# Score matmuls on sixteen 32x32 tiles, attends on 64x32 tiles and re-ordered queues in a graph-attention kernel

## The chip, the cores and the metric

One core of a Trainium2 chip. The time is the device time of one execution in microseconds (us); the median over the runs of a version counts, and a profile of one execution shows where it goes. The engines are TensorE (PE, its weight loads PEld), VectorE (DVE), ScalarE (ACT), GpSimd (POOL) and SyncE (SP), whose queue issues all transfers here.

## The reference

Two directions of graph attention over 32 batch elements of 128 nodes with 512 features, 16 heads of 32, keys from the first 20 nodes only:

```python
q_exp = where(x.sum(-1) == 0, 0, cond)                     # 32 x 128 x 512
self_feat = concat([x, q_exp]) @ W_self.T + b_self
output = self_feat
for d in range(2):
    A = adj if d == 0 else swapaxes(adj, 1, 2)             # 11 edge labels
    A = A[:, :, :20, :]
    kv = self_feat[:, :20]
    aff = (self_feat @ Wq[d].T + bq[d]) . (kv @ Wk[d].T + bk[d]) / sqrt(32)   # per head
    aff = where(A.sum(-1) > 0, aff, -9e15) + (A @ w_bias + b_bias)
    w = softmax(aff)
    output += (w @ kv) @ Wout[d, head].T + bout[d]
return x + relu(output)
```

## The kernel before, in words

Features lie on the partitions, tokens along the free dimension. Products that need fp32 are made of three matmuls of a high and a low part (`three_pass`, L319): ScalarE rounds (`*_hi`), VectorE or GpSimd subtracts (`*_lo`). The work has these stages, and each engine has its own order of work written out by hand; semaphores tie them.

**Start.** SyncE loads x of the key tokens in four chunks and W_self in four row chunks, alternately (L241), then cond, its weights, the second half of the key tokens in one transfer, six small tensors, and the key, value and query weights (32 tiles of 128x512 through ten staging slots). `kv_main(h, o)` (L333) makes the self features of the key tokens, half h, output chunk o, from all four row chunks; `kv_sums` marks rows that are zero, `kv_cond` adds the condition's part. ScalarE copies each result out of PSUM twice (`kv_out`, L543) and VectorE subtracts (`kv_low`, L711).

**Keys and values.** 16 key blocks (L385) into kT, then 10 value blocks (L393), written through v_out to v_dram (L269), so that `load_values` (L219) can bring the values of a group back as block matrices v_bd in 8 transfers with rows of 128 bytes.

**Groups.** Eight groups of four batch elements. A pass g of the main loop (L479) makes the scores and attends of group g, and the self features and queries of n = g+1. For TensorE: `scores` of four elements (each 32 fp32 matmuls of a 32-row, 20-column tile with 128 columns, written to two PSUM banks; a fp32 matmul is two instructions), `self_features` (four blocks, L417), `queries` (eight blocks, L428) with the attends between them. `scores` sends head pair hp from row tile j to column tile j xor 2*(hp%2), so eight of the sixteen tiles are in use. `attend` (L458) is 8 fp32 matmuls of 128x64 tiles, in two column tiles, into bank 7. `self_features` and `queries` share three PSUM banks in a ring (MAIN, `main_bank`, L156).

The chain of an element (g,b): scores, VectorE `turn_scores` (32x32 transposes, L774), GpSimd `add_comb` (mask and bias, L963), VectorE `top` (maximum, L777), GpSimd `shift` (L974), ScalarE `exponent` (L600), VectorE `total` and `invert` (L782, L787), GpSimd `normalise` (L981), VectorE `turn_weights` (L792), attend, VectorE `add_heads` (L802: out_ps plus self features) and `result` (L808: max with 0, plus x_res), SyncE `store` (L236). Three s buffers and two w buffers rotate.

For the next group: ScalarE `fill_kv` (L570) copies the key tokens' features into sf (twice), `self_out` (L581) writes each self block twice, VectorE `self_low` (L761) subtracts, GpSimd `kv_low` (L958) and `x_low`, `x_fold` (L937, L943) do the same for x. VectorE makes mask and bias of group n+1 from the adjacency (`edge_count`, `edge_weight`, `edge_bias`, L719 to L741) in two halves k, in one buffer adj_sb. `load_adj` (L201) waits until the half before has been reduced; `spread_comb` (L206) spreads the result in four transfers.

SyncE's order in a pass (L290): store (g-1,3), x_res of (g,0) and (g,1), adjacency half 0, store (g,0), x_res (g,2), x_raw of n+2, comb half 0, adjacency half 1, store (g,1), x_res (g,3), comb half 1, store (g,2), values of n. Before storing, it waits for `result`; before loading x_res, for the store from the same buffer.

**Last group.** Its queries are made in two halves of 256 tokens (L150), with scores and attends between them.

## Time and profile before

| | us |
|---|---|
| median of 3 runs | 450.83 |
| lowest, highest | 450.67, 453.25 |
| the profiled execution | 452.71 |
| its span in the trace | 450.4 |
| TensorE busy in the span | 420.2 |
| VectorE, GpSimd, ScalarE busy | 305.7, 219.9, 174.9 |

The profile is of one execution; its span runs from the first to the last recorded instruction or transfer, and 2.3 us of the execution's own time lie outside. An engine's busy time counts where it executes, also if a shared port slows it.

### The profile page before, as it was taken

Reading aid. Unit: us, or ns where it says so; the run is one execution under the profiler, and the core shown is the slowest. Engines: PE = TensorE matmul, PEld = TensorE weight load, DVE = VectorE, ACT = ScalarE, POOL = GpSimd, SP = SyncE. Lnnn points to the kernel's source line nnn. Section 1 sums busy time; section 2 is a strip of 40 time slices with the busy share of each in tenths; the row PEclk is TensorE's granted clock in tenths of the full one; section 3 lists DMA queues with packets and bytes.
Section 4 is the critical chain, followed back from the end, with each engine's and each line's share of the span. In section 5 each row is a group of like instructions: output and inputs, shape, how many; then the busy total and the mean of one; then the engine's idle time right before and its main releaser. Section 6 shows DMA issues by size and latency. Waiting matters only on the chain.

```text
span 450.4 us, 10095 instructions
## 1 busy us (share of the span) xinstructions
PE 420.2 (93%) x4284; PEld 356.8 (79%) x4284; DVE 305.7 (68%) x385; ACT 174.9 (39%) x277; POOL 219.9 (49%) x171
## 2 busy tenths in 40 slices
PE   4999999999999999998999899989999999999933
PEld 3889988888798778877877787878777877899932
DVE  2171364431278976987797789778966896686885
ACT  4376280653334314523442353135323432443310
POOL 5500037131467806860695268527833681474652
PEclk9999999999999999999999999999998999999995
DMA  8670365541311335232524243434332313412322
GB/s 279 210 239 2 115 213 165 154 115 45 88 49 41 95 93 165 87 85 61 163 87 110 72 125 91 110 76 118 125 95 58 116 47 95 107 57 66 81 94 90
DMA packets 58891, 48.27 MB, mean 107 GB/s; under 512 B 29664, under 2 KB 44512, under 8 KB 58848
## 3 DMA queue, kind: packets, MB, share of 16 engines
q1 hardware_dynamic: 58848, 47.65, 36.7%
q8 instruction: 33, 0.54, 0.5%
q14 instruction: 10, 0.08, 0.1%
HBM read 35.31 MB, written 11.01 MB: 103 GB/s over the span
## 4 chain that ended last, share of the span: by engine, by line
PE 62%; DVE 20%; DMA 6%; issue 4%; SPq 3%; ACT 2%; POOL 2%; ACTq 0%; POOLq 0%
PE psum L323 17%; PE psum L324 16%; PE psum L325 16%; PE psum L454 7%; DMA adj_sb<-in_adj_dram 5%; PE psum L469 4%; DVE adj_sb L727 4%; DVE wT L799 3%; DVE t_red L785 3%; SPq L212 3%; DVE x_res L813 2%; DVE s L774 2%; DVE t_red L780 2%; PE psum L426 1%; DVE count L722 1%
## 5 line engine op out<-in xcount | busy, mean ns | idle before, releaser
L323 PE MATMUL psum<-sf_hi,wq_hi 128*128 128x512 f32 (+1 forms) x288 | 110.0, 382 | 0.9 <-DVE sf_lo L763 0.9
L324 PE MATMUL psum<-sf_lo,wq_hi 128*128 128x512 f32 (+1 forms) x288 | 105.6, 367 | 0.0
L325 PE MATMUL psum<-sf_hi,wq_lo 128*128 128x512 f32 (+1 forms) x288 | 105.4, 366 | 0.0
L597 ACT ACTIVATE qT<-psum,bq_c 128x512 f32<-128x512 f32 (+1 forms) x72 | 46.2, 642 | 128.2 <-PE psum L325 127.7
L940 POOL TENSOR_TENSOR x_lo<-x_raw,x_hi 128x864 fp32r<-128x864 f32 x16 | 33.0, 2061 | 73.9 <-ACT x_hi L568 73.9
L323 PEld LDWEIGHTS psum<-sf_hi,wq_hi 128*128 128x128 f32 x288 | 54.3, 188 | 14.7 <-issue 4.0
L324 PEld LDWEIGHTS psum<-sf_lo,wq_hi 128*128 128x128 f32 x288 | 54.3, 189 | 9.0 <-issue 1.0
L325 PEld LDWEIGHTS psum<-sf_hi,wq_lo 128*128 128x128 f32 x288 | 54.3, 189 | 9.1
L969 POOL TENSOR_TENSOR s<-s,comb 128x640 f32<-128x640 f32 x32 | 49.8, 1559 | 18.5 <-DVE s L774 17.9
L986 POOL TENSOR_TENSOR w<-s,t_red 128x640 f32<-128x640 f32 x32 | 43.8, 1372 | 19.9 <-DVE t_red L790 19.9
L469 PE MATMUL psum<-wT,v_bd 128*64 128x128 f32 x512 | 37.4, 291 | 16.6 <-DVE sf L806 9.2
L469 PEld LDWEIGHTS psum<-wT,v_bd 128*64 128x64 f32 x512 | 29.4, 143 | 26.1 <-issue 16.8
L323 PE MATMUL psum<-x_hi,wv_hi 128*128 128x432 f32 x128 | 47.8, 374 | 0.0
L325 PE MATMUL psum<-x_hi,wv_lo 128*128 128x432 f32 x128 | 45.8, 358 | 0.0
L324 PE MATMUL psum<-x_lo,wv_hi 128*128 128x432 f32 x128 | 45.8, 358 | 0.0
L977 POOL TENSOR_TENSOR s<-s,t_red 128x640 f32<-128x640 f32 x32 | 41.4, 1304 | 8.3 <-DVE t_red L780 8.3
L960 POOL TENSOR_TENSOR sf_lo<-sf,sf_hi 128x320 fp32r<-128x320 f32 x8 | 7.0, 875 | 76.5 <-ACT sf_hi L579 76.5
L774 DVE STREAM_TRANSPOSE s<-psum 128x1024 f32<-128x1024 f32 x32 | 39.6, 1240 | 6.1 <-PE psum L454 5.9
L722 DVE TENSOR_REDUCE count<-adj_sb 128x80 f32<-128x880 int32 x16 | 17.0, 1061 | 37.8 <-DMA adj_sb<-in_adj_dram 37.8
L799 DVE STREAM_TRANSPOSE wT<-w 128x1024 f32<-128x1024 f32 x32 | 39.5, 1234 | 1.6 <-POOL w L986 0.9
L780 DVE TENSOR_REDUCE t_red<-s 128x32 f32<-128x640 f32 x32 | 25.3, 790 | 21.0 <-POOL s L969 20.8
L454 PE MATMUL psum<-qT,kT 32*20 32x128 f32 x2048 | 35.0, 274 | 1.3 <-ACT qT L597 1.3
(84 smaller groups left out, 752.5 us busy)
## 6 DMA issues: line engine op xcount, KB each, us to landing
x_res<-in_xT_dram SPq DMA_DIRECT2D x32, 256.0 KB, 2.7
out_dram<-x_res SPq DMA_DIRECT2D x32, 256.0 KB, 2.3
adj_sb<-in_adj_dram SPq DMA_DIRECT2D x16, 440.0 KB, 4.0
x_raw<-in_xrT_dram SPq DMA_DIRECT2D x16, 432.0 KB, 3.8
v_dram<-v_out SPq DMA_DIRECT2D x10, 256.0 KB, 2.3
v_bd<-v_dram SPq DMA_DIRECT2D x64, 40.0 KB
stage<-in_WkT_dram SPq DMA_DIRECT2D x8, 256.0 KB, 4.7
stage<-in_WoT_dram SPq DMA_DIRECT2D x8, 256.0 KB, 5.8
```

The costliest lines, as they stand in the source:

```text
L323: nc.tensor.matmul(ps, a_hi(c), b_hi(c), start=(c == 0), stop=False)
L324: nc.tensor.matmul(ps, a_hi(c), b_lo(c), start=False, stop=False)
L325: mm = nc.tensor.matmul(ps, a_lo(c), b_hi(c), start=False, stop=(close and c == FC - 1))
L454: mm = nc.tensor.matmul(aff[b % 2][to:to + M, hp % 2, cols], kT[j * MP:(j + 1) * MP, hp, i * M:(i + 1) * M], qT[j * MP:(j + 1) * MP, hp, b ...
L469: mm = nc.tensor.matmul(out_ps[rows, hp // 2 * N:(hp // 2 + 1) * N], v_bd[:, b, hp, :], wT[i % 2][:, hp % 2 * (HP // 2) + hp // 2, :], sta ...
L597: nc.scalar.activation(qT[:, hp, toks], main_bank(("query", g, o))[:, 0:toks.stop - toks.start], ACT.Identity, bias=bq_c[:, hp:hp + 1]).th ...
L774: nc.vector.transpose(s[i % 3][:].rearrange("p a m -> p (a m)"), aff[b % 2].rearrange("p a n -> p (a n)")).then_inc(s_done, 1)
L780: nc.vector.tensor_reduce(t_red[i % 3][:], s[i % 3][:, :, 0:M], AX_X, ALU.max).then_inc(s_maxed, 1)
L799: nc.vector.transpose(wT[i % 2][:].rearrange("p h n -> p (h n)"), w[i % 2][:].rearrange("p a m -> p (a m)")).then_inc(wt_done, 1)
L969: nc.gpsimd.tensor_tensor(view, view, comb[g % 2][:, b, :].rearrange("p (q m) -> p q m", q=NB).unsqueeze(1).broadcast_to([P, HP, NB, M]), ...
L977: nc.gpsimd.tensor_tensor(s[i % 3][:, :, 0:M], s[i % 3][:, :, 0:M], t_red[i % 3][:].unsqueeze(2).broadcast_to([P, HP * NB, M]), ALU.subtra ...
L986: nc.gpsimd.tensor_tensor(w[i % 2][:, :, 0:M], s[i % 3][:, :, 0:M], t_red[i % 3][:].unsqueeze(2).broadcast_to([P, HP * NB, M]), ALU.mult). ...
```

## The change

- `scores(g, b)` now makes two elements, b and b+1, in one block (b = 0 and 2): matmul (hp, j, k) goes from row tile j to column tile j xor flip(hp, b+k), so that all sixteen 32x32 tiles are used, into four banks (banks 0 to 3; each element's aff is one pair of banks, reused by the next pair after `turn_scores`).
- `attend` splits each contraction in two halves of 64 rows: 16 fp32 matmuls on 64x32 tiles, half into a ring bank ("heads") and half into bank 7. `add_heads` adds the two in two instructions. The ring is banks 6, 4, 5 and holds the heads too.
- v_bd becomes two buffers without zero blocks, loaded one group ahead in four transfers with 1 KB rows; v_out is stored in two transfers per block.
- A second adjacency buffer; `load_adj` waits for its own buffer and runs a group ahead.
- The relu moves to ScalarE (`clamp`), the addition of x to GpSimd (`result`); from element 26 of 32 on both stay with VectorE.
- Start: twelve dummy matmuls; W_self in output chunks, key tokens in more pieces; `kv_keep` on VectorE, `kv_round` on ScalarE, `kv_part` on GpSimd in place of `kv_out` and `kv_low`.
- All queues are re-ordered. The core of the diff:

```diff
-        aff = [psum[:, 3:5, :], psum[:, 5:7, :]]
+        aff = [psum[:, 0:2, :], psum[:, 2:4, :]]
+        RING = (6, 4, 5)
+        def flip(hp, b):
+            return 2 * (hp // 2 % 2) + b % 2
+        def head_slot(hp):
+            return hp // 2 % 2 * (HP // 2) + hp // 4 * 2 + hp % 2
...
             def load_adj(g, k):
-                if g * 2 + k > 0:
-                    sp.wait_ge(adj_step, (g * 2 + k - 1) * 5 + 3)
+                if g > 0:
+                    sp.wait_ge(adj_step, ((g - 1) * 2 + k) * 5 + 3)
+                elif k == 1:
+                    sp.wait_ge(key_mm, NKEY)
...
             for g in range(G):
                 n = g + 1
...
                     store(g - 1, 3)
                     load_res(g, 0)
                     load_res(g, 1)
-                if n + 1 < G:
-                    load_adj(n + 1, 0)
+                    if n < G:
+                        load_values(n)
                 store(g, 0)
                 load_res(g, 2)
...
                     load_raw(n + 2, 0)
                     load_raw(n + 2, 1)
...
                     spread_comb(n + 1, 0)
-                    load_adj(n + 1, 1)
+                if n + 2 < G:
+                    load_adj(n + 2, 0)
                 store(g, 1)
                 load_res(g, 3)
...
                     spread_comb(n + 1, 1)
+                if n + 2 < G:
+                    load_adj(n + 2, 1)
                 store(g, 2)
-                if n < G:
-                    load_values(n)
...
+            for _ in range(WARM):
+                nc.tensor.matmul(bank[7][:, 0:P], ones[:], ones[:], start=True, stop=True)
+            for o in range(FC):
+                pe.wait_ge(w_split, split_index(WV) + o + 1)
+                kv_main(0, o, first_half if o == 0 else None)
...
-                for hp in range(HP):
-                    cols = slice(hp // 2 * N, (hp // 2 + 1) * N)
-                    for j in range(4):
-                        to = (j ^ (hp % 2 * 2)) * MP
-                        mm = nc.tensor.matmul(aff[b % 2][to:to + M, hp % 2, cols], kT[j * MP:(j + 1) * MP, hp, i * M:(i + 1) * M],
-                                              qT[j * MP:(j + 1) * MP, hp, b * N:(b + 1) * N], start=True, stop=True)
-                mm.then_inc(aff_done, 1)
+                for r in range(4):
+                    for f in range(2):
+                        hp = r // 2 * 4 + f * 2 + r % 2
+                        cols = slice(r * N, (r + 1) * N)
+                        for k in range(2):
+                            for j in range(4):
+                                to = (j ^ flip(hp, b + k)) * MP
+                                mm = nc.tensor.matmul(
+                                    aff[k][to:to + M, f, cols], kT[j * MP:(j + 1) * MP, hp, (i + k) * M:(i + k + 1) * M],
+                                    qT[j * MP:(j + 1) * MP, hp, (b + k) * N:(b + k + 1) * N], start=True, stop=True)
+                mm.then_inc(aff_done, 2)
...
                 for hp in range(HP):
-                    rows = slice(hp % 2 * 2 * DH, (hp % 2 + 1) * 2 * DH)
-                    mm = nc.tensor.matmul(out_ps[rows, hp // 2 * N:(hp // 2 + 1) * N], v_bd[:, b, hp, :],
-                                          wT[i % 2][:, hp % 2 * (HP // 2) + hp // 2, :], start=True, stop=True)
+                    f = hp // 2 % 2
+                    for e in range(2):
+                        rows, to = slice((e ^ f) * 2 * MP, ((e ^ f) + 1) * 2 * MP), (hp % 2 * 2 + e) * DH
+                        mm = nc.tensor.matmul((out_ps if f else own)[to:to + DH, hp // 4 * N:(hp // 4 + 1) * N],
+                                              v_bd[g % 2][rows, b, hp, :], wT[i % 2][rows, head_slot(hp), :],
+                                              start=True, stop=True)
...
+            def clamp(g, b):
+                i = g * GB + b
+                act.wait_ge(sf_added, i + 1)
+                own = sf[g % 2][:, :, b, :]
+                nc.scalar.activation(own, own, ACT.Relu).then_inc(sf_clamped, 1)
...
             def add_heads(g, b):
+                own = sf[g % 2][:, :, b, :].rearrange("p (c q) n -> p q c n", q=2)
+                first = main_bank(("heads", g, b))[:, 0:2 * N].rearrange("p (c n) -> p c n", c=2)
+                nc.vector.tensor_tensor(own[:, 0], first, own[:, 0], ALU.add)
+                second = out_ps[:, 0:2 * N].rearrange("p (c n) -> p c n", c=2)
+                nc.vector.tensor_tensor(own[:, 1], second, own[:, 1], ALU.add).then_inc(sf_added, 1)
...
+            def result(g, b):
+                i = g * GB + b
+                pool.wait_ge(sf_clamped, i + 1)
+                pool.wait_ge(xres_full[b % 2], (i // 2 + 1) * 16)
+                nc.gpsimd.tensor_tensor(x_res[:, b % 2], sf[g % 2][:, :, b, :], x_res[:, b % 2], ALU.add
+                                        ).then_inc(result_done, 1)
```

The order of a pass g > 0 afterwards (n = g+1, n+1 < G), per engine:

- TensorE: self(n,0); scores (g,0) and (g,1); self(n,1..3); sums(n+1); scores (g,2) and (g,3); queries(n,0..1); attend(g,0); queries 2, 3; attend 1; queries 4 to 6; attend 2; query 7; attend 3.
- ScalarE: clamp(g-1,3); round_self(n,0); fill_kv(n); keep_self(n,0); self_out 1, 2; exponent 0; self_out 3; exponent 1; round_x twice; query_out 0, 1; clamp 0; exponent 2; query_out 2, 3; exponent 3; clamp 1; query_out 4 to 6; clamp 2; query_out 7.
- VectorE: add_heads(g-1,3); turn_scores 0; self_low(n,0), which also waits for keep_self; turn_scores 1; top 0; self_low 1; top 1; self_low 2, 3; mark; total 0; invert 0; total 1; turn_scores 2; turn_weights 0; invert 1; turn_scores 3; top 2; add_heads 0; turn_weights 1; total 2; invert 2; top 3; edge_count 0; edge_weight 0; add_heads 1; turn_weights 2; edge_bias 0; total 3; invert 3; edge_count 1; add_heads 2; turn_weights 3; edge_weight 1; edge_bias 1.
- GpSimd: result(g-1,3); kv_low(n); add_comb 0, 1; shift 0, 1; normalise 0; x_low 0; add_comb 2; normalise 1; shift 2; result 0; add_comb 3; normalise 2; shift 3; x_low 1; result 1; x_fold 0; normalise 3; x_fold 1; result 2.

## Rows read from the trace of the kernel before

**Rows 1.** The page, engines and its clock row.
```profile
PE 420.2 (93%) x4284; PEld 356.8 (79%) x4284; DVE 305.7 (68%) x385; ACT 174.9 (39%) x277; POOL 219.9 (49%) x171
...
PEclk9999999999999999999999999999998999999995
```

**Rows 2.** TensorE's timeline, score blocks (L454) and an attend (L469): start us, us, what.
```profile
122.56 0.40 PE L454 MATMUL psum<-qT,kT 32*20 32x128 f32 x10 [0.78 <-ACT qT L597]
...
252.39 1.13 PE L454 MATMUL psum<-qT,kT 32*20 32x128 f32 x64
...
258.75 1.13 PE L454 MATMUL psum<-qT,kT 32*20 32x128 f32 x64
...
265.10 2.01 PE L454 MATMUL psum<-qT,kT 32*20 32x128 f32 x128
267.03 1.09 PE L469 MATMUL psum<-wT,v_bd 128*64 128x128 f32 x16
...
383.26 0.40 PE L454 MATMUL psum<-qT,kT 32*20 32x128 f32 x11
```

**Rows 3.** Windows: us; PE, PEld, DVE, ACT, POOL busy; PEclk, DMA, GB/s.
```profile
252.50:295.90 43.40, 42.04 (x478) 34.66 (x482) 35.29 (x44) 15.89 (x24) 25.39 (x19) 1.00 0.38 102
...
430.00:450.40 20.40, 6.84 (x120) 5.40 (x101) 15.09 (x18) 1.47 (x2) 8.44 (x6) 0.70 0.24 81
```

**Rows 4.** Waits: us in total, times, longest us.
```profile
DVE count L722 <- DMA adj_sb<-in_adj_dram: 37.8, 7, 17.7
...
PE psum L469 <- DVE sf L806: 9.2, 7, 2.0
```

**Rows 5.** The chain that ended last, in order of time, end of one group.
```profile
286.71 4.09 DMA adj_sb<-in_adj_dram
...
294.76 1.09 PE psum L469 x16
```

**Rows 6.** TensorE's timeline in three windows of 0.06 to 0.2 us.
```profile
258.75 0.33 PE L454 MATMUL psum<-qT,kT 32*20 32x128 f32 x8
...
258.75 0.44 PE L454 MATMUL psum<-qT,kT 32*20 32x128 f32 x16
...
267.03 0.44 PE L469 MATMUL psum<-wT,v_bd 128*64 128x128 f32 x4
```

**Rows 7.** Groups of instructions by line and shape: busy us, mean ns, idle before.
```profile
L969 POOL TENSOR_TENSOR s<-s,comb 128x640 f32<-128x640 f32 x32 | 49.8, 1559 | 18.5 <-DVE s L774 17.9
...
L977 POOL TENSOR_TENSOR s<-s,t_red 128x640 f32<-128x640 f32 x32 | 41.4, 1304 | 8.3 <-DVE t_red L780 8.3
...
L774 DVE STREAM_TRANSPOSE s<-psum 128x1024 f32<-128x1024 f32 x32 | 39.6, 1240 | 6.1 <-PE psum L454 5.9 <-DVE comb_c L738 0.2
...
L813 DVE SCALAR_TENSOR_TENSOR x_res<-sf,x_res 128x512 f32<-128x512 f32 x32 | 34.6, 1082 | 1.6 <-DVE comb_c L738 1.3
...
L806 DVE TENSOR_TENSOR sf<-psum,sf 128x512 f32<-128x512 f32 x32 | 21.4, 670 | 3.2 <-PE psum L469 3.2
```

**Rows 8.** Timelines of GpSimd and of TensorE in the first 32 us.
```profile
3.62 0.86 POOL L993 TENSOR_TENSOR xk_lo<-xk_raw,xk_hi 128x320 fp32r<-128x320 f32 x1 [2.68 <-ACT xk_hi L607]
...
14.47 0.47 PE L324 MATMUL psum<-xk_lo,wv_hi 128*128 128x320 f32 x1
...
14.93 0.31 PE L323 MATMUL psum<-xk_hi,wv_hi 128*128 128x320 f32 x1
...
31.65 0.31 PE L323 MATMUL psum<-kv_hi,wk_hi 128*128 128x320 f32 x1
```

**Rows 9.** VectorE's timeline, one residual addition.
```profile
270.52 1.96 DVE L813 SCALAR_TENSOR_TENSOR x_res<-sf,x_res 128x512 f32<-128x512 f32 x1
```

**Rows 10.** TensorE's timeline, an attend of the tail.
```profile
441.57 1.98 PE L469 MATMUL psum<-wT,v_bd 128*64 128x128 f32 x16 [7.42 <-DVE wT L799]
```

**Rows 11.** TensorE's timeline at a gap in the loop, and the window behind it.
```profile
338.76 1.70 PE L469 MATMUL psum<-wT,v_bd 128*64 128x128 f32 x16 [1.97 <-DVE sf L806]
...
340.40:342.30 1.90, 1.90 (x66) 1.44 (x65) 1.83 (x3) 0.00 (x0) 0.00 (x0) 0.50 0.11 22
```

More of the change, by code:

```diff
@@ L407, in fresh @@
                 else:
[L408 removed]
+                    last = max(v for v in range(NKV + NKEY + NVAL) if early_bank(v) == RING[i])
                     pe.wait_ge(*early_freed(last))
@@ L497, in _ @@
                 attend(g, 1)
-                queries(n, 4)
-                queries(n, 5)
+                if n == G - 1:
+                    break
+                for o in range(4, 7):
+                    queries(n, o)
                 attend(g, 2)
-                queries(n, 6)
                 queries(n, 7)
@@ L504, in _ @@
             g, n = G - 2, G - 1
-            for o in range(4):
-                queries(n, o)
-            attend(g, 1)
             for o in range(4, HP + 1):
@@ L1009, in _ @@
             pool.wait_ge(key_mm, NKEY)
-            nc.gpsimd.memset(v_bd[:], 0.0).then_inc(v_zeroed, 1)
+            for k in range(2):
+                nc.gpsimd.memset(v_bd[k][:], 0.0).then_inc(v_zeroed, 1)
             for h in range(2):
```

427 lines of the change are left out of this document (232 added, 195 removed).

## The prediction

> **What bounds the kernel now.** I read the page first. TensorE is busy for 93% of the span, no other engine for over 68% [rows 1]. Then the timeline of TensorE's small matmuls. The group loop starts at 122.56 and its last pass at 383.26: six passes in 260.7 us, so 43.45 us a group [rows 2]. The windows show such a group with TensorE busy for 42.0 of 43.4 us, VectorE 35.3 and GpSimd 25.4 [rows 3]. So TensorE's work is the limit of 6 groups, and only 1.4 us a group is idle. The waits name that idle time: attend waited for add_heads seven times, 9.2 us in all, and VectorE had itself waited 37.8 us for the adjacency transfer [rows 4]. The chain shows how they hang together: the load of adj_sb was issued at 286.71, behind the spreading of comb, took 4.09 us, and add_heads and the last attend of the group stand behind it [rows 5]. Before the loop TensorE is limited by data and by a slow first stretch; after the last queries it idles in a long chain of VectorE and GpSimd (6.8 us busy of 20.4, [rows 3]).
>
> **Scores on sixteen tiles.** A score block of one batch element is 64 instructions in 1.13 us, two in a row take 2.01 [rows 2]. In narrow windows they start in bursts: 8 instructions within about 0.05 us, then nothing until the next 8, 0.11 us later (a block of 8 spans 0.33, of 16 spans 0.44) [rows 6]. A burst is one head pair on four tiles, and the next pair sits on the other four. Two bursts, 0.22 us, is what one tile needs for its own fp32 matmul. So eight tiles are full, and it is neither issue nor weight loads that limit: 8 starts need 0.05 us of every 0.11. The new block sends pairs of elements to 16 tiles. A round of 16 matmuls (32 instructions) needs 32 x 0.0067 = 0.21 us of issue (0.0067 from 8 starts in 0.05 us) against 0.22 us of tile time: it just fits. Four rounds, 0.88 us plus the same tail of 0.2, make a pair about as long as one element now. Per group: 1.13 + 1.13 + 2.01 = 4.27 becomes 2 x 1.13, saving 2.0, and with one switch between tile shapes less 2.1 us. Bounds: nothing saved if 16 tiles don't run together, and half of 4.27, since a round cannot be shorter than the tile's own time.
>
> **Attends on 64x32 tiles.** Now 16 instructions on two column tiles, 1.09 us, in bursts of two 0.11 us apart (4 in 0.44) [rows 2, 6]. After: 32 instructions on 8 tiles, 4 on a tile instead of 8, so four steps of 0.11 are saved: 0.44 each, 1.75 a group. Bounds: 0 (the row tiles exclude each other) to 0.5.
>
> The trace has already a case of several row tiles that write one bank: each score burst has four, at full rate [rows 6]. The Trainium skill (TensorEngine Tiling, Gotcha 1: PSUM Pressure) says that different row tiles can't access the same PSUM bank simultaneously. By that rule two of the new attend's matmuls, which write one bank from both row halves, would take turns, and the attends would save nothing: 428 by the sum below in place of 418. The bursts in the row disagree as long as the partitions differ, as they do in the attend too.
>
> **The second adjacency buffer and the queues.** edge_count no longer waits for a transfer started a few us before: it is now started half a group earlier. The 1.4 us of TensorE idle goes. That leaves 43.45 - 2.1 - 1.75 - 1.4 = 38.2 us of TensorE work a group. What is late next is VectorE. It loses `result`: 4 a group at a mean of 1.08 us [rows 7]. add_heads becomes two instructions of 256 columns instead of one of 512 at 0.67; the nearest rows bound a half between 0.34 (proportional) and 0.67 (all fixed). I take 0.42, so +0.2 each. VectorE: 35.3 - 4.3 + 0.8 = 31.8 us of 38.2. Work and latency along its queue matter now. GpSimd gets 4 residual additions: 128x512 lies between the 128x320 of xk_lo at 0.86 [rows 8] and the 128x640 of the shift at 1.30 [rows 7], so 1.15, perhaps 1.3 with two plain inputs: 25.4 + 5 = 30.4. ScalarE gets 4 clamps of about 0.6, 15.9 + 2.6, and is never full. `result` on VectorE took 1.08 us in the mean [rows 7], 1.96 at most, while GpSimd worked beside it [rows 9]; that is a cost of sharing that the remaining two-input operations of the edges keep, and more often. Estimate +0.5 us a group (bounds 0 and 2.5), inside the lateness below.
>
> **The head of a group**, which decides what VectorE's lateness costs. Set 0 where TensorE starts self_features(n,0), and let VectorE reach add_heads(g-1,3) at D. Then: add_heads to D+0.8; clamp on ScalarE to D+1.5; `result` on GpSimd to D+2.8; the two copies of fill_kv, which wait for it, to D+4.3; keep_self to D+4.9; self_low(n,0) to D+5.6; turn_scores(g,1) 1.24, add_comb 1.56 (kv_low and the first add_comb stand before it), top, self_low 1 and 2, shift 1.30 and the exponent ahead of the last round on ScalarE [rows 7]; the others, 0.6 to 0.8 each, are estimated from add_heads' 0.67 as passes of like width. self_low(n,3) ends at about 11.2 + D or 13, whichever is later. Two self_features take 6.36 less one score block, so 2.55 each [rows 2]; queries(n,0) can start at 2.55 + 1.1 + 7.6 + 0.7 (sums, as estimated from 432 columns twice) + 1.1 = 13.1. So up to D = 2 nothing is lost, and after that each us costs one. Walking VectorE's new queue on from there with the same rows, edge_bias(n+1,1), its last item, ends at 40.0 to 40.6 against a group of 38.2 to 38.4: D is 1.7 to 2.4. With coarse durations (full means, each instruction separate) the same walk closes at D = 3 and 40.0 us. SyncE's queue adds a little: load_res(g,3) stands behind spread_comb(n+1,0), load_adj, store(g,1) and the wait for that store, and lands 3 to 3.5 us into the next group, half a us after `result` wants it. I add 1.0 us to 38.2: **39.2 us a group**, -4.25 each, **-25.5** for six.
>
> The new waits: self_low now waits for sf_kept as well, but GpSimd's `result` in front of kv_low, and fill_kv behind it, are the heavy ones, as walked. Attends 1 to 3 find their weights ready 2 us ahead. Loading values a group ahead into a second v_bd and with longer rows takes work from SyncE that TensorE did not wait for: 0.
>
> **The start.** TensorE's 320-column matmuls are 0.27 apart until 14.7 and 0.15 after (14.47 lasts 0.47, 14.93 lasts 0.31), and keys start at 31.65 [rows 8]. By these spacings the first stretch ran at 1.2 GHz and the second at 2.4, though the clock row of the page reads full speed from the start [rows 1]. Twelve dummy matmuls from about 1 us put 5 us of work in front, so real matmuls should find 2.4 GHz at about 6 us. Weights by output chunk let kv_main(0,0) run once one weight tile and four xk chunks are there: GpSimd's four xk_lo at 0.86 [rows 8] end at 8.2. From there four outputs at 1.8 = 15.0 less 1.1 for the first that ran along, 13.9; sums and the condition product 4.0; four more outputs and the closing matmuls 8.9: keys at 26.8. The three-engine splitting of kv (add, round, subtract) ends in time for keys 0 and 1, and at most 0.4 late for key 2. Saved: 31.65 - 27.2 = **-4.5** (bounds -2 if the clock rises no earlier, -5.5). Between there and the loop TensorE has few gaps and the change alters no matmul: 0. The value stores, doubled in number, start earlier than now: 0, up to +1.
>
> **The last pass and the tail.** To the last score block TensorE has 46 us now; less 2.1 + 1.75 and one block of 1.1 pairs, 41.5, but attend(6,0) now comes after two half-width queries while its weights are ready at 17.6: a stall of 1.4, then 0.9 at attend 1, and the wait for the last query stays. Saved **-1.6** (bounds 0, -4). In the tail the chain is the same, but the two attends, 1.98 each at the lower clock [rows 10], lose 0.85 each, and two-part add_heads gives back 0.2: **-1.5**.
>
> **Sum.** -4.5 - 25.5 - 1.6 - 1.5 = -33.1. The profiled execution took 452.71 (span 450.4 and 2.3 around it): it would take 419.6. It lies 1.9 above the median of 450.83; median to median, **418**.
>
> **Rivals.**
> 1. *TensorE alone binds* (D stays under 2, no stall in the last pass): 38.2 a group, start -5: 409 to 412. For it: 31.8 of VectorE's work in 38.2. Against: the walk. It is the edge of the likeliest.
> 2. *One packing gives nothing*: either the sixteen tiles are held by issue (0.21 of 0.22 us leaves no room) or the attend's row halves exclude each other. Work goes to 40 to 40.3 a group, lateness then vanishes: 6 x 3 + 4.5 + about 1 saved, 425 to 431. Neither works: 42.2 a group, 439. Against: eight tiles are full and independent now.
> 3. *VectorE and GpSimd bind*: all edge operations at their shared price (2.5 us a group) and an added `result` above 1.3: 40.0 to 40.9 a group, 424 to 430.
> 4. *Slower than before*, at one place: GpSimd's `result(g-1,3)` at the head of the group, waiting for ScalarE's clamp and for x_res, which SyncE loads only after its waits for comb. Lateness beyond D = 2 costs TensorE one for one, and a gap of 1.97 us has a price of its own: after it the granted clock was 0.50 and the attend took 1.70 instead of 1.09 [rows 11]; a longer one in each group would add about 1.8. It decides for slower from 4.2 us beyond D = 2: 38.2 + 1 + 4.2 + 1.8 = 45.2 a group, 456. Against: I find half a us at that place. At 3 us beyond it is no change, 446 to 455.
>
> **Chances.** Likeliest (with 1; 409 to 424): 0.61. One packing only: 0.16 (the attends the failing one: 0.06 of it). Neither: 0.06. Rival 3: 0.10. Rival 4 slower 0.03, no change 0.04. About 1% is what a measurement of this kernel tells from no change. Faster by over 1%: 0.93; within 1%: 0.04; slower: 0.03. The range 409 to 431 leaves out "neither", rival 4 and a little below.
>
> **What would show it.** Right: 128 score instructions in one block of about 1.1 us; 32 attend instructions in about 0.65; score blocks g,0 39.2 apart; no wait of VectorE for adj_sb; keys at about 27; a short wait at queries(n,0) for sf_lo if D passed 2. Wrong: score pairs at 2 us or attends still at 1.1 (rival 2); large waits of fill_kv for x_res (rival 4); the 0.47 us matmuls still there after 9 us (start).

## The result, and the profile after

| | before | after |
|---|---|---|
| median, us | 450.75 (4 runs, 450.13 to 453.25) | 432.11 (4 runs, 431.00 to 433.67) |
| the profiled execution, its span | 452.71, 450.4 | 431.65, 429.9 |
| first score block of the loop | 122.56 | 127.02 |
| start of the loop's first block | 122.56 (scores) | 124.36 (self features) |
| a group | 43.45 | 39.97 |
| start of the last pass to the end of the span | 67.1 | 65.7 |

The ratio is 0.958 with an interval of 0.953 to 0.963: faster by 4.2%. The forecast was 418 and 409 to 431, so it came 14 us short, just outside the range. The sum of the forecast was -33.1 on the profiled execution's span; the span lost 20.5. It comes apart like this: start +1.8 where -4.5 was forecast, six groups -20.9 where -25.5 was, last pass and tail -1.4 where -3.1 was. These three misses are 6.3, 4.6 and 1.7, together 12.6; the rest lies in how the two profiled executions stand to their medians. Medians leave out slow runs, of which the kernels after have one: 456.10 us at a granted clock of 0.84, among the six of both_early below.

The engines' row of the page, as [rows 1]. TensorE has 15.6 us less work, GpSimd 37.6 more.

```profile
PE 404.6 (94%) x4820; PEld 338.2 (79%) x4820; DVE 293.7 (68%) x394; ACT 187.8 (44%) x298; POOL 257.5 (60%) x205
```

TensorE's timeline through one group, as [rows 2]: start, length, what (its first three attends, 0.67 each, are left out). The next group's first score block closes it.

```profile
246.93 1.89 PE L491 MATMUL psum<-qT,kT 32*20 32x128 f32 x128
...
257.32 1.86 PE L491 MATMUL psum<-qT,kT 32*20 32x128 f32 x128
...
283.56 0.67 PE L510 MATMUL psum<-wT,v_bd 64*32 64x128 f32 x32
...
286.89 1.87 PE L491 MATMUL psum<-qT,kT 32*20 32x128 f32 x128
```

The first thing to see is 1.89 and 1.86 where the forecast had 1.1. The scores cost 3.75 us a group; they cost 1.13 + 1.13 + 2.01 = 4.27 [rows 2]. The attends did come down, from 1.09 to 0.67. From 246.93 to 286.89 are 39.96 us, and a window of 40 us (columns as in [rows 3]) has no idle time in it (42.04 of 43.40 were busy [rows 3]), while VectorE, ScalarE and GpSimd stand close to the forecast's 31.8, 18.5 and 30.4.

```profile
247.00:287.00 40.00, 40.00 (x551) 32.27 (x564) 32.05 (x44) 18.48 (x28) 30.38 (x23) 1.00 0.40 112
```

The moved operations, in the groups of instructions (columns as in [rows 7]): the halves of add_heads at 0.42, the clamp at 0.63, the addition on GpSimd at 1.29. They were forecast at 0.42, 0.6 and 1.15 to 1.3.

```profile
L1018 POOL TENSOR_TENSOR x_res<-sf,x_res 128x512 f32<-128x512 f32 x26 | 33.5, 1288 | 30.7 <-ACT sf L636 25.9 <-DMA x_res<-in_xT_dram 4.4
...
L636 ACT ACTIVATE sf<-sf 128x512 f32<-128x512 f32 x26 | 16.4, 632 | 34.0 <-DVE sf L863 34.0
```

The waits (us in all, times, longest), as [rows 4]. VectorE's 37.8 us of waiting for the adjacency is 4.4, all in one wait, and no attend in the six groups waits for add_heads: the two waits of the last line are in the last pass. New are those for kv_lo and, with 2.2 and 1.7 us, the ones for onehot and v_out that the next view shows; all three are ahead of the loop.

```profile
DVE count L774 <- DMA adj_b<-in_adj_dram: 4.4, 1, 4.4
...
PE psum L355 <- POOL kv_lo L1030: 2.1, 2, 1.6
...
PE psum L510 <- DVE sf L863: 3.6, 2, 2.6
```

TensorE's timeline says where, in the brackets (idle time before, and what ended it). Its first two lines show the clock: matmuls of 320 columns fall from 0.47 to 0.31 us at 7.07, where the forecast had about 6.

```profile
6.54 0.47 PE L356 MATMUL psum<-xk_lo,wv_hi 128*128 128x320 f32 x1
7.07 0.31 PE L355 MATMUL psum<-xk_hi,wv_hi 128*128 128x320 f32 x1
...
27.98 0.42 PE L355 MATMUL psum<-kv_hi,wk_hi 128*128 128x320 f32 x1 [0.42 <-POOL kv_lo L1030]
...
33.39 0.42 PE L355 MATMUL psum<-kv_hi,wk_hi 128*128 128x320 f32 x1 [1.63 <-POOL kv_lo L1030]
...
81.78 0.50 PE L355 MATMUL psum<-wo_hi,kv_hi 128*128 128x512 f32 x1 [1.69 <-ACT v_out L594]
...
92.80 0.47 PE L460 MATMUL psum<-onehot,cvec 128*128 128x432 f32 x1 [2.20 <-DVE onehot L806]
```

Keys start at 27.98 (31.65 before [rows 8], 27.2 forecast). From there to the loop TensorE took 90.9 us before and takes 96.4 now, of which 89.2 and 90.0 are busy. One profile places these points only roughly: in the seven kernels with changed scores below, whose start is the same as here, keys start at 27.86 to 29.33 and the first scores at 126.64 to 128.59.

Three other engines' timelines give the reason. ScalarE could not copy out a block of values for 16.21 us, because the store that frees v_out was not done. In SyncE's queue the stores begin at 74.73, behind spread_comb(0,1) and three loads; the adjacency that it spreads was asked for at 58.33. And VectorE made the splits of three key weights, 3.66 us, ahead of the copies that GpSimd's kv_lo needs.

```profile
81.14 0.60 ACT L594 ACTIVATE v_out<-psum 128x512 f32<-128x512 f32 x1 [16.21 <-DMA v_dram<-v_out]
```

```profile
58.33 0.33 SPq L228 DMA_DIRECT2D adj_b<-in_adj_dram  x1
...
70.28 2.38 SPq L236 DMA_DIRECT2D comb<-comb_c  x4
...
74.73 20.98 SPq L301 DMA_DIRECT2D v_dram<-v_out  x20
```

```profile
24.81 3.66 DVE L752 TENSOR_TENSOR wk_lo<-stage,wk_hi 128x512 fp32r<-128x512 f32 x3
```

### The profile page after: what moved, and what is told of

Read it like the earlier page. It is cut to its first block, busy times and chain, and to the rows that moved or that the text cites. A ratio compares the mean times of both kernels' runs of the same rounds, so it can differ in the third digit from the quotient of the medians.

```text
span 429.9 us, 11237 instructions
## 1 busy us (share of the span) xinstructions
PE 404.6 (94%) x4820; PEld 338.2 (79%) x4820; DVE 293.7 (68%) x394; ACT 187.8 (44%) x298; POOL 257.5 (60%) x205
## 4 chain that ended last, share of the span: by engine, by line
PE 83%; DMA 5%; DVE 4%; POOL 3%; SPq 2%; issue 2%; ACT 1%; ACTq 0%; POOLq 0%
PE psum L355 24%; PE psum L356 22%; PE psum L357 22%; PE psum L491 7%; PE psum L510 4%; DMA v_dram<-v_out 3%; DMA adj_b<-in_adj_dram 2%; PE psum L460 2%; PE psum L449 1%; POOL kv_lo L1030 1%; DMA xk_raw<-in_xkT_dram 1%; DVE wk_lo L752 1%; PE psum L405 1%; POOL s L1039 1%; SPq L301 1%
## 5 line engine op out<-in xcount | busy, mean ns | idle before, releaser
L355 PE MATMUL psum<-sf_hi,wq_hi 128*128 128x512 f32 (+1 forms) x288 | 108.9, 378 | 0.9 <-DVE sf_lo L817 0.8
L996 POOL TENSOR_TENSOR x_lo<-x_raw,x_hi 128x864 fp32r<-128x864 f32 x16 | 38.0, 2378 | 44.5 <-ACT x_hi L600 44.5
L1056 POOL TENSOR_TENSOR w<-s,t_red 128x640 f32<-128x640 f32 x32 | 40.7, 1276 | 27.2 <-DVE t_red L844 27.2
L1018 POOL TENSOR_TENSOR x_res<-sf,x_res 128x512 f32<-128x512 f32 x26 | 33.5, 1288 | 30.7 <-ACT sf L636 25.9
L357 PE MATMUL psum<-x_hi,wv_lo 128*128 128x432 f32 x128 | 45.8, 358 | 0.0
L356 PE MATMUL psum<-x_lo,wv_hi 128*128 128x432 f32 x128 | 45.8, 358 | 0.0
L853 DVE STREAM_TRANSPOSE wT<-w 128x1024 f32<-128x1024 f32 x32 | 39.2, 1227 | 1.5 <-POOL w L1056 1.5
L817 DVE SCALAR_TENSOR_TENSOR sf_lo<-psum,bself_c,sf_hi 128x432 fp32r<-128x432 f32 x32 | 21.2, 663 | 23.7 <-ACT sf_hi L616 16.4
L510 PE MATMUL psum<-wT,v_bd 64*32 64x128 f32 x1024 | 22.4, 284 | 12.6 <-DVE wT L853 7.8
L649 ACT ACTIVATE s<-s 128x640 f32<-128x640 f32 x32 | 23.6, 736 | 19.7 <-POOL s L1047 19.3
L510 PEld LDWEIGHTS psum<-wT,v_bd 64*32 64x32 f32 x1024 | 13.5, 109 | 22.8 <-issue 20.9
```

Source lines behind the costliest of these rows:

```text
L355: nc.tensor.matmul(ps, a_hi(c), b_hi(c), start=(c == 0), stop=False)
L356: nc.tensor.matmul(ps, a_hi(c), b_lo(c), start=False, stop=False)
L357: mm = nc.tensor.matmul(ps, a_lo(c), b_hi(c), start=False, stop=(close and c == FC - 1))
L510: mm = nc.tensor.matmul((out_ps if f else own)[to:to + DH, hp // 4 * N:(hp // 4 + 1) * N], v_bd[g % 2][rows, b, hp, :], wT[i % 2][rows, he ...
L853: nc.vector.transpose(wT[i % 2][:].rearrange("p h n -> p (h n)"), w[i % 2][:].rearrange("p a m -> p (a m)")).then_inc(wt_done, 1)
L996: nc.gpsimd.tensor_tensor(x_lo[:, :, cols], x_raw[:, h], x_hi[:, :, cols].bitcast(F32), ALU.subtract).then_inc(x_split, 1)
```

## The experiments

All are edits of the kernel after. Their times are compared with it (432.11, span 429.9); the ratios and intervals are to the kernel before, as in the result. One run means the profiled execution alone, whose differences of one or two us say little; what counts there is the length of the score block. The other times are medians of four or five.

### What holds a pair of score blocks at 1.87 us

Four rounds of 0.22 were expected. Either the weight loads hold the block, or the columns that stream, or the starts of so many instructions, or the pattern of tiles.

**Half of the weight columns.**

```diff
-  aff[k][to:to + M, f, cols], kT[j * MP:(j + 1) * MP, hp, (i + k) * M:(i + k + 1) * M],
+  aff[k][to:to + M // 2, f, cols], kT[j * MP:(j + 1) * MP, hp, (i + k) * M:(i + k) * M + M // 2],
```

> Leaves out the scores of every element's last 10 of 20 keys: each score matmul has 10 weight columns instead of 20, and still 128 moving columns. Theory A (weight loads set the pace of a block on sixteen tiles): a pair block of 128 instructions falls from 1.8 us to 1.1 to 1.2, the group from 40.0 to about 38.7. Theory B (the streaming of columns through the tiles or into PSUM sets it): 1.8 us, group 40.0. Theory C (issue at 14 ns for each instruction): 1.8 us as well.

432.59 us in one run, span 430.7. The first block of a group is no shorter (the second takes 1.83 for 1.86):

```profile
287.82 1.95 PE L491 MATMUL psum<-qT,kT 32*10 32x128 f32 x128
```

The weights' width is not what holds it.

**Half of the moving columns.**

```diff
-  aff[k][to:to + M, f, cols], ...
-  qT[j * MP:(j + 1) * MP, hp, (b + k) * N:(b + k + 1) * N], start=True, stop=True)
+  aff[k][to:to + M, f, r * N:r * N + N // 2], ...
+  qT[j * MP:(j + 1) * MP, hp, (b + k) * N:(b + k) * N + N // 2], start=True, stop=True)
```

> Leaves out the scores of the last 64 of each element's 128 nodes: 64 moving columns, weights as before. Theory A: the block stays at 1.7 to 1.8 us. Theory B: it falls to 1.0 or below, group 38.4. Theory C: 1.8 us.

429.72 us in one run, span 427.9.

```profile
285.96 1.53 PE L491 MATMUL psum<-qT,kT 32*20 32x64 f32 x128
```

Half of the columns takes 0.34 us off 1.87 (and 0.43 off the 1.86 of a group's second block). If streaming alone held the block, the rounds (four of 0.4 or so) would have been halved. So part of the block goes with the columns and the larger part does not.

**Eight tiles again**, one element after the other in the same block.

```diff
-                for r in range(4):
-                    for f in range(2):
-                        ...
-                        for k in range(2):
+                for k in range(2):
+                    for r in range(4):
+                        for f in range(2):
+                            ...
```

> The same matmuls of a pair, but element by element, so that only eight tiles are in use at a time. If sixteen tiles gave what the trace suggests (1.8 us a block against two blocks of 0.87 plus one tail of 0.2, 1.95): the block is 1.95, a group 40.0 becomes 40.3, the whole 2 us slower, ratio 1.005. If sixteen tiles together had been worth the 2 us forecast: 16 us slower.

434.18 us (433.46 to 436.47), ratio 0.963, interval 0.959 to 0.967.

```profile
288.78 2.01 PE L491 MATMUL psum<-qT,kT 32*20 32x128 f32 x128
```

It is the 2.01 that two blocks in a row took before [rows 2]. So sixteen tiles are worth 0.14 us a pair, 0.28 a group (40.25 for 39.97) and some 2 us in all. The other quarter us that the scores gained a group comes from making two blocks one: 4.27 to 4.02.

**Another order of the same matmuls**: all of a row tile's matmuls in a row.

```diff
                 for r in range(4):
-                    for f in range(2):
-                        ...
-                        for k in range(2):
-                            for j in range(4):
+                    for j in range(4):
+                        for f in range(2):
+                            ...
+                            for k in range(2):
```

> The same 64 matmuls of a score pair, but within a round the four of one row tile follow each other (row tile outermost, bank and element inside) instead of four different row tiles. Theory D (a weight load must wait while its own row tile streams): the block gets longer than 1.8 us, 2.2 or more. Rival (the order of tiles in a round has no part in it; a fixed step of about 16.7 ns for each fp32 matmul plus the turn-round of a wave): 1.8 us, same time.

433.39 us in one run, span 431.3. The first blocks of the groups take 1.86 to 1.94 us, the second 1.86, as in the kernel after. Not the order either.

**A quarter of the moving columns** (32), so that tile time is no bound any more.

```diff
+  aff[k][to:to + M, f, r * N:r * N + N // 4], ...
+  qT[j * MP:(j + 1) * MP, hp, (b + k) * N:(b + k) * N + N // 4], start=True, stop=True)
```

> Leaves out the scores of the last 96 of each element's 128 nodes: 32 moving columns. Theory: a step of 16.7 ns for each fp32 matmul (two instructions) is a floor, 64 x 16.7 = 1.07 us for the starts of a block, a little above it with the turn-rounds: 1.1 to 1.3 us from the first start to the last. Rival (time falls with the columns): 0.6 us or less.

429.90 us in one run, span 427.8. Windows on the block that begins at 286.31 count the instructions started up to their end. Their fields behind the busy time are the count, the clock, the DMA share and GB/s:

```profile
286.31:286.41 0.10, 0.10 (x24) 1.00 1.16 82
...
286.31:286.71 0.40, 0.40 (x49) 1.00 0.43 77
...
286.31:287.11 0.80, 0.80 (x97) 1.00 0.69 223
```

24 instructions are off in the first 0.1 us; in the last 0.4 us shown it is 48: 8.3 ns each, 16.7 ns for an fp32 matmul of two. Sixty-four matmuls at that pace are 1.07 us, and the two blocks of this group last 1.39 and 1.26. This is the floor. The 6.7 ns an instruction that the forecast took from a burst of eight [rows 6] are the pace of a beginning.

The kernel before shows it too, in a burst late in a block. In windows from 265.10 that end at 265.15, 266.31 and 266.39 the instructions started by then are 8, 89 and 95:

```profile
265.10 0.33 PE L454 MATMUL psum<-qT,kT 32*20 32x128 f32 x8
...
265.10 1.48 PE L454 MATMUL psum<-qT,kT 32*20 32x128 f32 x89
...
265.10 1.55 PE L454 MATMUL psum<-qT,kT 32*20 32x128 f32 x95
```

The first burst of eight is off in 0.05 us. The twelfth (instructions 89 to 96) needs over 0.08 of the 0.11 us that a burst has. On eight tiles that still fits; on sixteen, four such bursts, 0.32 us, would have to fit into a round of 0.22.

The same is seen at full width. The block of the kernel after that begins at 286.89, seen in windows that end 0.40, 0.80 and 1.20 us after (last figure: the instructions started by then):

```profile
286.89 0.57 PE L491 MATMUL psum<-qT,kT 32*20 32x128 f32 x33
...
286.89 1.06 PE L491 MATMUL psum<-qT,kT 32*20 32x128 f32 x67
...
286.89 1.46 PE L491 MATMUL psum<-qT,kT 32*20 32x128 f32 x99
```

After the first 0.40 us, 66 start in 0.8 us: 12 ns an instruction, more than the floor and more than the 0.22 us a round of tile time (6.9 ns). The starts are not even: the window to 287.72 has the same 67 as the one to 287.69, so there is a pause between rounds.

**Is the floor one of weights, or of tiles?** Two more, both at 32 moving columns: half of the weight columns as well, and eight tiles. The edits are those above, together.

> Leaves out the scores of the last 96 nodes of each element and of its last 10 keys: 32 moving and 10 weight columns on sixteen tiles. With 32 and 20 columns the 128 starts of a block took 1.07 us. Theory F (a fixed step of 16.7 ns for each fp32 matmul): 1.07 us again. Theory A (the loads of the weights' columns make this step, 20 columns in 16.7 ns): 0.55 to 0.7 us.

> Leaves out the scores of the last 96 nodes of each element, on eight tiles at a time. Theory F: the step belongs to the instructions, not to the number of tiles: 1.07 us for 128 starts here too. Rival (the step is a price of sixteen tiles at once; on eight a burst at 6.7 ns an instruction can be kept up): 0.85 us, or less.

427.41 and 430.29 us, one run each (spans 425.5 and 428.3). The same second block of a group in the one and the other:

```profile
294.55 1.24 PE L491 MATMUL psum<-qT,kT 32*10 32x32 f32 x128
```

```profile
296.64 1.26 PE L491 MATMUL psum<-qT,kT 32*20 32x32 f32 x128
```

1.26 with eight tiles, 1.24 with half of the weights, 1.26 with neither: the floor hangs neither on the weights' width nor on the number of tiles. At 128 columns sixteen tiles start one round in 16 x 16.7 ns = 0.27 us instead of the 0.22 that their tile time would allow. That would be 1.07 us for four rounds and a block of 1.3. Why it takes 1.87, 12 ns an instruction with neither bound reached, stays open. That a round of sixteen matmuls is held until the oldest of the round before are done, so that the two don't overlap, fits the pause but was only argued: the trace does not name the tile of a matmul.

**What shorter scores would bring.** In the quarter-width kernel the scores are shorter by about 1.1 us a group, but six groups averaged 39.6 us, 0.4 less than after. TensorE's waits show the rest (the seventh is ahead of the loop):

```profile
PE psum L355 <- DVE sf_lo L817: 5.6, 7, 1.2
```

Queries wait for self_low 0.8 us a group. This is lateness of VectorE of the kind that the forecast priced at 1.0; in the six groups of the kernel after it does not show, as the longer scores cover it.

### What the second adjacency buffer is worth

**One buffer**, loaded as in the kernel before, all else as after.

```diff
-        adj_sb = [adj_a[:], adj_b[:, 0:NB * M * L].rearrange("p (a l) -> p a l", l=L)]
+        adj_sb = [adj_a[:], adj_a[:]]
...
-                if g > 0:
-                    sp.wait_ge(adj_step, ((g - 1) * 2 + k) * 5 + 3)
-                elif k == 1:
-                    sp.wait_ge(key_mm, NKEY)
+                if g * 2 + k > 0:
+                    sp.wait_ge(adj_step, (g * 2 + k - 1) * 5 + 3)
...
+                if n + 1 < G:
+                    load_adj(n + 1, 0)
                 store(g, 0)
...
-                if n + 2 < G:
-                    load_adj(n + 2, 0)
+                if n + 1 < G:
+                    load_adj(n + 1, 1)
```

> One adjacency buffer again, loaded at the places of the kernel before. Theory (the step of the prediction): edge_count waits for its transfer, add_heads(g,2) stands behind it, attend(g,3) waits 1.0 to 1.5 us and a group goes from 40.0 to about 41.2: 6 us slower. Rival: TensorE's attend 3 comes late enough now, the wait is covered: same time within 1 us. In the start its half (0,1) is loaded 9 us earlier, which may give 1 to 2 us back by earlier value stores.

462.39 us (462.26 to 463.63), ratio 1.023, interval 1.016 to 1.029: 30 us slower than after, and slower than before. Both theories had expected far less. The waits, then VectorE's timeline at the end of a group that begins at 217.56, then SyncE's and TensorE's:

```profile
DVE count L770 <- DMA adj_a<-in_adj_dram: 53.2, 7, 19.4
...
PE psum L506 <- ACT qT L639: 22.9, 6, 5.3
```

```profile
254.75 1.07 DVE L770 TENSOR_REDUCE count<-adj_a 128x80 f32<-128x880 int32 x1 [5.14 <-DMA adj_a<-in_adj_dram]
...
256.40 1.24 DVE L849 STREAM_TRANSPOSE wT<-w 128x1024 f32<-128x1024 f32 x1
```

```profile
250.76 0.58 SPq L226 DMA_DIRECT2D adj_a<-in_adj_dram  x1
```

```profile
257.74 0.67 PE L506 MATMUL psum<-wT,v_bd 64*32 64x128 f32 x32 [3.46 <-ACT qT L639]
...
259.35 0.56 PE L351 MATMUL psum<-x_hi,wv_hi 128*128 128x432 f32 x1
259.71 0.56 PE L352 MATMUL psum<-x_lo,wv_hi 128*128 128x432 f32 x1
...
262.65 1.86 PE L487 MATMUL psum<-qT,kT 32*20 32x128 f32 x128
```

The attend's wait is put down to ScalarE's qT: the copy of the last query ends at 257.72. But this attend waits for an earlier query's copy alone. What it reads is wT, and turn_weights ends at 256.40 + 1.24 = 257.64, 0.1 us before it starts. That transpose stands in VectorE's queue behind two halves of add_heads and edge_count, and edge_count stood 5.14 us for the transfer. So the last attend begins 40.2 us into the group. In the kernel before it began 42.4 us into it (294.76 [rows 5] after 252.39 [rows 2]), and there the next scores came straight behind it, at 295.78:

```profile
294.76 1.09 PE L469 MATMUL psum<-wT,v_bd 128*64 128x128 f32 x16 [1.36 <-DVE sf L806]
```

The transfer is asked for 33.2 us into the group, where it was 34.3 before (286.71 [rows 5]), so the chain through it is about as long as ever. TensorE's work ahead of the last attend is not: 40.2 less the wait of 3.5 is 36.7, against 41.0 (42.4 less 1.4). Of these 4.3 us the scores and three attends saved 1.8; the larger part is the first block of self features, some 2.6, which the new order puts behind the last attend. TensorE thus comes to the attend earlier than its weights do, by what the change saves and by the new order; no run separates the two. And after the wait the matmuls of 432 columns start 0.36 us apart, against 0.20 in the kernel after, in that block of self features; the clock of the window says 0.76:

```profile
256.00:263.00 7.00, 5.26 (x78) 4.45 (x79) 5.67 (x9) 2.08 (x4) 1.58 (x2) 0.76 0.17 43
```

A group takes 262.65 - 217.56 = 45.1 us, 5.1 more than after: 3.5 of the wait and 1.6 of the clock (the last attend to the next scores take 4.91, against 286.89 - 283.56 = 3.33). The six groups average (398.85 - 123.90) / 6 = 45.8, which makes 35 us; 3.1 of them come back at the start, where the first scores begin at 123.90 instead of 127.02. There the second half of the first group's adjacency is loaded earlier in this kernel, as in the kernel before.

**One buffer, and clamp and addition back on VectorE**, to see if the price came from the way that the moved operations and the single buffer work together.

```diff
-        LAST_DVE = (G - 2) * GB + 2
+        LAST_DVE = 0
```

with the calls of clamp and `result` put back where VectorE had them, and the single buffer's edits.

> One adjacency buffer, and clamp and addition of x on VectorE: both parts undone together. With one buffer alone a group took 45.1 us, TensorE waiting 5 us at attend 3 for ScalarE's query_out, which stands behind the clamp, which waits for add_heads(g,2) behind edge_count. Theory (the loss is that of the pair: ScalarE's queue carries VectorE's wait for the transfer on to the queries): without the clamp TensorE waits only for add_heads itself, as in the kernel before, 1.5 to 2.5 us, a group takes 41.5 to 42.5, the whole 440 to 446. Rival (the buffer alone costs it, whoever adds x): a group stays at 45, the whole at 460 to 464.

465.01 us (464.03 to 467.14), ratio 1.031, interval 1.026 to 1.036. It is no cheaper: the interplay is refuted. Its groups average 46.1 us. Here the trace names the transpose, which ends at 302.95, again 0.1 us before the attend:

```profile
303.05 1.11 PE L506 MATMUL psum<-wT,v_bd 64*32 64x128 f32 x32 [4.33 <-DVE wT L843]
```

After 4.33 us of idle time even the attend ran at 1.11 instead of 0.67.

### What the clamp and the addition were worth

> Clamp and addition of x back on VectorE as one instruction behind add_heads, all 32 elements; ScalarE and GpSimd lose theirs. Theory (VectorE would be near the limit): its work goes from 31.9 to about 36 us of a group of 40.0, its last edge_bias ends 4 us later, sf_lo comes late for queries(n,0): group 41 to 42, 6 to 12 us slower. Rival (a group of 40.0 has slack on both engines): group 40.0, the same time.

The edit is the one above, with two adjacency buffers. 431.42 us (430.98 to 434.80), ratio 0.956, interval 0.950 to 0.962: the same as after. A window of 40 us in the loop:

```profile
250.00:290.00 40.00, 40.00 (x536) 32.27 (x535) 34.76 (x48) 15.72 (x25) 25.33 (x19) 1.00 0.40 112
```

VectorE has 34.76 us of work in 40 instead of 32.05, and TensorE still has no idle time. In this kernel, with scores of this length, the move is worth nothing.

### The start

**No dummy matmuls.**

```diff
-        WARM = 12
+        WARM = 0
```

> The twelve dummy matmuls left out (they compute nothing that is used). Theory: the clock rises after sustained work, so the first 320-column matmuls run 0.27 apart for about 4 us longer and keys start 2 us later, 30.0 instead of 28.0; whether the end moves depends on the value stage, which waits for stores: up to 2 us slower. Rival: GpSimd's low parts bind the first block anyway: keys start at 28.5 and the time is the same.

432.31 us (431.19 to 435.17), ratio 0.959, interval 0.954 to 0.964. In its timeline the matmuls of 320 columns change their spacing at 10.3:

```profile
9.79 0.47 PE L356 MATMUL psum<-xk_lo,wv_hi 128*128 128x320 f32 x1
10.31 0.31 PE L355 MATMUL psum<-xk_hi,wv_hi 128*128 128x320 f32 x1
```

So the dummies bring 2.4 GHz about 3 us earlier (7.07). Keys begin at 28.45 without them, 0.5 us later, which is less than the 1.5 us by which equal starts differ, and the loop's first scores at 126.94 against 127.02: nothing is left of it. In the kernel before, the change of spacing came at 14.7 [rows 8], 4.4 us later than here. Its first matmul of 320 columns started no later (5.35, here 5.74), but a wait of 0.97 us for a split weight stood behind the third, which this order does not have. That this wait kept the clock low for longer was not tested.

**Key weights split ahead of the copies.**

```diff
-            split_weight(WK)
+            for c in range(FC):
+                split_weight(WK + c)
             kv_keep(0)
...
-            for c in range(1, FC):
-                split_weight(WK + c)
```

> VectorE splits all four first key weight tiles before kv_keep(0) instead of three of them between kv_keep(3) and kv_keep(4). Theory: kv_keep(4) starts 3 us earlier, GpSimd's kv_lo ends in time for key block 2, the 2.1 us wait there goes, values start 2 us earlier (56.2); but the end of the value stage hangs on the stores to v_dram, so the whole gains under 1 us. Rival (TensorE's own work counts all through the start): 2 us faster.

430.95 us (428.94 to 432.59), ratio 0.953, interval 0.947 to 0.959. In its profile keys start at 27.49 without a wait, key 2 has none either, and the first scores come at 124.17, 2.9 us earlier and 2.5 below the lowest of the equal starts. The medians differ by 1.2, within what the runs scatter, so the gain in time is not shown.

**Four blocks of values stored ahead of spread_comb(0,1).**

```diff
+        EARLY = 4
...
             load_adj(1, 0)
-            spread_comb(0, 1)
-            load_adj(1, 1)
-            load_raw(1, 0)
-            load_raw(1, 1)
-            for i in range(NVAL):
+            store_values(0, EARLY)
+            spread_comb(0, 1)
+            load_adj(1, 1)
+            load_raw(1, 0)
+            load_raw(1, 1)
+            store_values(EARLY, NVAL)
```

> SyncE stores the first four value blocks before it waits for mask and bias (0,1), adjacency (1,1) and x of group 1. Theory: ScalarE's copy of value block 2 no longer waits 16 us for its buffer, values, self features and queries of group 0 run without the 4.7 us of waits (v_out 1.7, onehot 2.2, sf_lo 0.8), the main loop starts near 120.5 instead of 124.4: 3.5 to 4 us faster, ratio to before 0.950. Rival (the doubled number of stores, about 1.1 us each in SyncE's queue, sets the pace): the copies still end near 92, under 1 us faster.

427.18 us (426.96 to 430.19), ratio 0.946, interval 0.941 to 0.952. SyncE's queue, against the one shown above:

```profile
62.83 8.20 SPq L299 DMA_DIRECT2D v_dram<-v_out  x8
71.07 2.53 SPq L237 DMA_DIRECT2D comb<-comb_c  x4
...
75.70 14.30 SPq L299 DMA_DIRECT2D v_dram<-v_out  x12
```

TensorE's waits for v_out and for onehot are both gone, the first scores come at 122.48 instead of 127.02, and the time falls by 4.9. This cause is shown: the stores' place in the queue. With both edits:

> The two repairs of the start together. Theory (both were waits of TensorE in a chain that is full otherwise): the main loop starts near 117.8 instead of 124.4, the span is near 423.3, the median 425, ratio to before 0.943. Rival (the gains overlap, as both move the same value stage): loop start 119.8 as with the early stores alone, 427.

426.57 us (median of five), ratio 0.9445, interval 0.9415 to 0.9474. Its first scores come at 121.56, 0.9 earlier than with the early stores alone, within the scatter of equal starts. It is the lowest median; over early_stores it gains 0.6, which the runs can't tell from nothing.

## Why the prediction was right or wrong

**Scores on sixteen tiles: wrong, and the largest error.** The step that failed is "A round of 16 matmuls (32 instructions) needs 32 x 0.0067 = 0.21 us of issue [...] against 0.22 us of tile time: it just fits." A pace taken from the first eight starts was used for all 128, and with it "it is neither issue nor weight loads that limit: 8 starts need 0.05 us of every 0.11" was read from a block's first bursts alone; a late burst of a block of the same kernel needs over 0.08. The lasting pace, with little tile time in the way, is 8.3 ns an instruction, and at 128 columns it is 12; what adds the rest is open. The gain is 0.5 us a group instead of 2.1: 9.5 us less in six groups, and half of the 0.5 comes from joining two blocks, not from the tiles. The rival "held by issue" had been written down, with 0.21 of 0.22 named as what speaks for it; a margin of 5% on a number read off eight starts deserved more than the 0.10 that it had. Its 40 to 40.3 us a group is what came, 40.0.

**Attends: right.** -1.68 a group against -1.75. Two row halves write one bank in 0.67 us for 32 instructions. The Trainium skill (TensorEngine Tiling (Array Packing), Gotcha 1: PSUM Pressure) says that different row tiles can't access one bank at the same time; this trace disagrees for different partitions, with 0.67 us instead of the 1.09 that taking turns was to leave, as the score bursts of [rows 6] had already.

**The adjacency buffer: right in direction and mechanism.** The 1.4 us a group went. What the forecast did not say is how much hangs on this buffer: without it the shorter work ahead of the last attend, in part saved and in part moved behind it, turns into a wait and a slow clock, and the kernel is 2% slower than before. Rival 4 had this kind of price, wait plus clock, but at another place.

**VectorE's lateness: there, and hidden.** The 1.0 added to the group was meant for a TensorE of 38.2 us; TensorE took 40.0, and the lateness went into it. With shorter scores, 38.8 us of work, 0.8 a group of it appeared; at 38.2 it was not measured. That the group still came within 0.8 of the 39.2 is luck in part, as the two errors partly cancel: -0.5 - 1.7 - 1.4 = -3.6 by these parts, and the groups show -3.5; forecast -4.25.

**Clamp and addition: sizes right, worth nothing** by themselves, as vector_result shows; the forecast had counted on the 4.3 us taken from VectorE to keep the head of the group in time.

**The start: wrong.** Up to the keys it was nearly right (27.98 for 27.2). Its sum has a slip: 8.2 and four outputs at 1.8 are 15.4, not 15.0, and lead to keys at 27.2, from which the -4.5 is taken, not to 26.8. Two steps failed. "At most 0.4 late for key 2": it is 1.63, as three weight splits stand ahead of the copies. And "Between there and the loop TensorE has few gaps and the change alters no matmul: 0": the matmuls are the same, but SyncE's queue is not. spread_comb(0,1) waits for the adjacency, which now waits for the keys, and the value stores, twice as many, stand behind it. That is 1.69 + 2.20 us of idle time, and early_stores gives 4.5 of it back at the first scores. "0, up to +1" for the stores looked at their number and not at what they are queued behind. The dummy matmuls, which the forecast took for a good part of the 4.5, give at most 0.5 at the keys.

**Last pass and tail: half of it came.** Up to its last score block the last pass took 45.50 us and takes 44.82: -0.7 where -1.6 was forecast (by the forecast's own terms, 46 less 41.5 less 1.4 less 0.9, it would have been -2.2). The first four scores save 0.5 instead of 2.1, and the stalls are 1.2 us instead of 2.3. In the tail the attends are 1.11 each, as forecast, and from the first of them to the end it takes 7.3 us instead of 8.8, the whole -1.5. But "In the tail the chain is the same" failed. VectorE's first transpose used to start when one element's scores were done, 1.20 us into the block that began at 428.76, and now waits for both elements, 1.90 us into the block that begins at 409.02. Before, then after:

```profile
429.96 2.38 DVE L774 STREAM_TRANSPOSE s<-psum 128x1024 f32<-128x1024 f32 x2 [1.52 <-PE psum L454]
```

```profile
410.92 2.38 DVE L828 STREAM_TRANSPOSE s<-psum 128x1024 f32<-128x1024 f32 x2 [1.83 <-PE psum L491]
...
422.57 1.11 PE L510 MATMUL psum<-wT,v_bd 64*32 64x128 f32 x32 [7.81 <-DVE wT L853]
```

That is 0.7 us more at the head of the chain that ends last, so the tail gives 0.8 in all.

**Two more sums that do not close**, without weight for the result: two blocks of self features take (6.36 - 1.06) / 2 = 2.65 each, not 2.55, as the block behind the scores starts 1.06 us after them (253.45); and rival 4's 45.2 us a group leads to 454 with the savings of start and tail, not 456.

## What to carry to other kernels

Take a pace from a stretch as long as the one it is used for: the first starts of a block are faster than the rest, and a margin of a few per cent on them is none. A late burst of the same trace would have shown it. When a queue is re-ordered, walk it again for stages whose own work is unchanged; here stores that waited behind a transfer that waited for another engine cost 4.9 us, more than all dummy matmuls gave. When two blocks are joined, see who waited for the first alone. Before a saving on the busiest engine is counted, see which chain with a transfer in it ends just behind; where that chain is not shortened too, the saving can become a wait and then a slower clock.

## What the runs showed of the hardware

- Over a block of 64 fp32 matmuls on 32x32 tiles, with 32 moving columns, the starts come 16.7 ns apart (8.3 ns an instruction), with 10 or 20 weight columns on 16 tiles and with 20 on 8; the first 24 instructions start within 0.1 us.
- With 128 columns, sixteen tiles give a pair of blocks in 1.87 us where eight give 2.01.
- Behind gaps of 3.5 and 4.3 us in the loop, the matmuls of 432 columns start 0.36 us apart for some 2 to 3.5 us instead of 0.20, and an attend takes up to 1.11 us instead of 0.67: half speed, 1.2 GHz, after 2.4.
- A wait can be put down to an operation that only happened to end just then: before the last attend of single_adj the trace names "ACT qT", which ended at 257.72 and for which that attend does not wait; it was VectorE's transpose, which ended at 257.64, 0.1 us ahead of it as in single_adj_vector.
